# Linear attention of the first layer: products with q read from PSUM on VectorE, rows normalised on ScalarE

## The edit

VectorE multiplies both tiles' sums with q straight from PSUM, in halves of 8 heads; GpSimd's product is gone. ScalarE's copy of a half now waits for the product, and serves only as the carry. The sums lie in four banks of 4 heads in place of three of 6, 5 and 5. A norm's subtraction and division are done by ScalarE, a tile at a time (scale 1/std, bias -mean/std, the bias made by a small VectorE operation); VectorE then multiplies by the gain and adds the shift, each for two tiles at once. The order of work within a round changes on all four engines.

```diff
-HEADS_OF_BANK = (6, 5, 5)
+HEADS_OF_BANK = 4
...
-        hT_ps, oT_ps, y_ps = s.psum("l0_hT_ps", [P, 2, 256]), s.psum("l0_oT_ps", [P, 2, 256]), s.psum("l0_y_ps", [P, 2, 256])
-        proj_ps, cum_ps = s.psum("l0_proj_ps", [P, 2, 512]), s.psum("l0_cum_ps", [P, 3, 512])
+        turn_ps, y_ps = s.psum("l0_turn_ps", [P, 2, 2, P]), s.psum("l0_y_ps", [P, 2, 256])
+        hT_ps, oT_ps = turn_ps[:, 0], turn_ps[:, 1]
+        proj_ps, cum_ps = s.psum("l0_proj_ps", [P, 2, 512]), s.psum("l0_cum_ps", [P, H0, 512 // HEADS_OF_BANK])
...
+        def sums_of(heads):
+
+            return cum_ps[:, heads, 0:V0 * D0]
...
@@ gpsimd
...
-                def attend(n, par):
-                    cum_done.wait(pool, 6 * n + 6)
-                    sums_done.wait(pool, 2 * n)
-                    dst, sums, q = products(1, par)
-                    prod_done[1].mark(pool.tensor_tensor(dst, sums, q, ALU.mult))
...
                         rotate(n + 1, (b + 1) % 2)
-                        multiply(n + 1, (b + 1) % 2, [0])
-                    attend(n, b % 2)
-                    if in_range(i, b + 1, RING):
-                        multiply(n + 1, (b + 1) % 2, [1])
...
@@ scalar
...
+                def normalise(k, n, src):
+                    rstd_done[k].wait(act, n + 1)
+                    for t in range(2):
+                        last = act.activation(scaled[:, k, t, :], src[:, t, :], ACT.Identity, bias=shifted[:, k, t:t + 1],
+                                              scale=rstd[:, k, t:t + 1])
+                    scaled_done[k].mark(last)
...
-                    for k in range(BANKS):
-                        heads, width = bank(k)
-                        cum_ps_done.wait(act, 6 * n + 3 * t + k + 1)
-                        cum_done.mark(act.copy(cum[:, t, heads].rearrange("p h m d -> p (h m d)"), cum_ps[:, k, 0:width]))
+
+                    for k in range(2):
+                        prod_done.wait(act, 4 * n + 2 * t + k + 1)
+                        heads = slice(HALF * k, HALF * k + HALF)
+                        cum_done.mark(act.copy(cum[:, t, heads].rearrange("p h m d -> p h (m d)"), sums_of(heads)))
...
-                    sums(n, 0)
                     if in_range(i, b - 1, RING):
                         attended(n - 1)
+                    sums(n, 0)
                     if in_range(i, b + 2, RING):
                         root(0, n + 2)
                     if in_range(i, b + 1, RING):
                         rectify(n + 1, (b + 1) % 2)
-                    sums(n, 1)
+                    if in_range(i, b + 2, RING):
+                        normalise(0, n + 2, xin[:, (b + 2) % RING])
+                    if in_range(i, b - 1, RING):
+                        root(1, n - 1)
                     if in_range(i, b + 2, RING):
                         turn(n + 2)
                     if in_range(i, b - 1, RING):
-                        root(1, n - 1)
+                        normalise(1, n - 1, x1)
+                    sums(n, 1)
                     if in_range(i, b + 2, RING):
                         project(n + 2, b % 2)
                     if in_range(i, b - 1, RING):
                         root(2, n - 1)
+                        normalise(2, n - 1, normed)
...
@@ tensor
...
+                    for half in range(2):
+                        cum_done.wait(pe, 4 * n + 2 * t + half - 2 + 1)
+                        for k in range(BANKS // 2 * half, BANKS // 2 * half + BANKS // 2):
+                            pe.matmul(sums_of(heads_of(k)), upto_sb[:, :], kv[:, par, t, heads_of(k)].rearrange("p h m d -> p h (m d)"),
+                                      start=True, stop=False)
+                            last = pe.matmul(sums_of(heads_of(k)), last_sb[:, :],
+                                             cum[:, 1 - t, heads_of(k)].rearrange("p h m d -> p h (m d)"), start=False, stop=True)
+                        cum_ps_done.mark(last)
...
                     sums(n, 0, b % 2)
                     if in_range(i, b - 1, RING):
                         attended(n - 1)
+                        output(n - 1)
                     sums(n, 1, b % 2)
-                    if in_range(i, b - 1, RING):
-                        output(n - 1)
...
@@ vector
...
-                    def scale(self):
-                        mv_done[self.k].wait(dve, self.n + 1)
-                        for t in range(2):
-                            last = dve.scalar_tensor_tensor(scaled[:, self.k, t, :], self.src[:, t, :], mv[:, self.k, t, 0:1],
-                                                            mod(self.gain), ALU.subtract, ALU.mult)
-                        self.had = steps.mark(last)
-
                     def invert(self):
                         std_done[self.k].wait(dve, self.n + 1)
-                        self.had = steps.mark(dve.reciprocal(rstd[:, self.k, :], std[:, self.k, :]))
+                        steps.wait(steps.mark(dve.reciprocal(rstd[:, self.k, :], std[:, self.k, :])))
+                        rstd_done[self.k].mark(dve.scalar_tensor_tensor(shifted[:, self.k, :], mv[:, self.k, :, 0], -1.0,
+                                                                        rstd[:, self.k, :], ALU.mult, ALU.mult))
 
                     def finish(self, dst, shift):
 
-                        steps.wait(self.had)
-                        for t in range(2):
-                            last = dve.scalar_tensor_tensor(dst[:, t, :], scaled[:, self.k, t, :], rstd[:, self.k, t:t + 1],
-                                                            mod(shift) if isinstance(shift, int) else shift[:, t, :],
-                                                            ALU.mult, ALU.add)
-                        return last
+                        scaled_done[self.k].wait(dve, self.n + 1)
+                        steps.wait(steps.mark(dve.tensor_tensor(scaled[:, self.k], scaled[:, self.k], two(mod(self.gain)), ALU.mult)))
+                        return dve.tensor_tensor(dst, scaled[:, self.k], two(mod(shift)) if isinstance(shift, int) else shift, ALU.add)
...
-                def product(n, par):
-                    cum_done.wait(dve, 6 * n + 3)
-                    dst, sums, q = products(0, par)
-                    prod_done[0].mark(dve.tensor_tensor(dst, sums, q, ALU.mult))
+                def product(n, t, par):
+                    for k in range(2):
+                        cum_ps_done.wait(dve, 4 * n + 2 * t + k + 1)
+                        heads = slice(HALF * k, HALF * k + HALF)
+                        q = qk[:, par, t, 0:D].rearrange("p (h d) -> p h d", d=D0)[:, heads]
+                        prod_done.mark(dve.tensor_tensor(prod[:, t, heads], sums_of(heads).rearrange("p h (m d) -> p h m d", d=D0),
+                                                         q.unsqueeze(2).to_broadcast([P, HALF, V0, D0]), ALU.mult))
 
                 def reduce(n, t):
-                    prod_done[t].wait(dve, n + 1)
+                    prod_done.wait(dve, 4 * n + 2 * t + 2)
                     sums_done.mark(dve.tensor_reduce(nd[:, t], prod[:, t], AX.X, ALU.add))
...
                     steps.start(n * (A + B1 + B2 + C) + 2 * A + B1 - (C if has_c else 0) - (0 if has_b1 else A))
+                    product(n, 0, b % 2)
                     if has_a:
                         norm0 = Norm(0, n + 2, xin[:, (b + 2) % RING], M0_SCALE)
                         x_in[(b + 2) % RING].wait(dve, 32 * (i + (b + 2) // RING) + 32)
@@ -706,44 +703,42 @@
                         turned_at = turn(n + 1, (b + 1) % 2)
                     if has_a:
                         norm0.mean()
-                        norm0.scale()
                     if has_b1:
                         rotate(n + 1, turned_at)
                     if has_a:
                         norm0.invert()
-                        hT_ps_done.wait(dve, n + 2)
-                        h_done.mark(norm0.finish(h, M0_SHIFT))
                     if has_c:
                         norm1, norm2 = Norm(1, n - 1, x1, M0_SCALE2), Norm(2, n - 1, normed, M0_GAIN2)
-                    product(n, b % 2)
-                    if has_c:
                         y_ps_done.wait(dve, n)
                         gated_at = steps.mark(dve.tensor_tensor(x1[:, :, :], y_ps[:, :, 0:D], two(mod(M0_GATE)), ALU.mult))
+                        add_x(n - 1, (b - 1) % RING, gated_at)
+                        norm1.stats()
+                    if has_a:
+                        hT_ps_done.wait(dve, n + 2)
+                        h_done.mark(norm0.finish(h[:, :, :], M0_SHIFT))
+                    if has_c:
+                        norm1.mean()
                     reduce(n, 0)
                     if has_c:
-                        add_x(n - 1, (b - 1) % RING, gated_at)
-                        norm1.stats()
-                        norm1.mean()
-                        norm1.scale()
+                        norm1.invert()
+                    product(n, 1, b % 2)
+                    if has_c:
```

(62 more changed lines are left out.)

## The program it belongs to

```python
h = layernorm(x) * (1 + ca) + sa
q, k, v = h @ wq, h @ wk, h @ wv            # 16 heads of 8
Q, K = relu(rope(q)), relu(rope(k))
kv_cumsum = cumsum(einsum('blhd,blhm->blhdm', K, v), axis=1)
k_cumsum = cumsum(K, axis=1)
num = einsum('blhd,blhdm->blhm', Q, kv_cumsum)
den = einsum('blhd,blhd->blh', Q, k_cumsum)
x = x + ga * ((num / (den + EPS)) @ wo)
h = layernorm(x) * (1 + cb) + sb
x = x + gb * (layernorm(h + outs) * ln_g + ln_b)
# outs is the routed attention; its capacity is 8 // 16 = 0 rows a head here, so outs is zero
```

## Where the time went without the edit

| | before |
|---|---|
| time, median of 3 | 3275.36 us (3273.02 to 3275.45) |
| profiled execution | 3270.99 us, span 3269.2 us |
| granted TensorE clock, mean | 0.945 |
| busy: TensorE, VectorE, ScalarE, GpSimd | 2828.9, 2418.3, 1374.5, 887.4 us |

### One profiled run, no edit

The page is one execution under the profiler, slowest core; times in us unless marked ns, Lnnn a source line. Parts: engine busy times, 40 slices in busy tenths (PEclk is TensorE's granted clock), DMA queues, the critical chain, the costliest instruction groups (busy, mean ns, idle before and its releaser), DMA issues. The chain is left out here.

```text
span 3269.2 us, 91992 instructions
## 1 busy us (share of the span) xinstructions
PE 2828.9 (87%) x37618; PEld 2435.9 (75%) x37618; DVE 2418.3 (74%) x5212; ACT 1374.5 (42%) x3000; POOL 887.4 (27%) x920
## 2 busy tenths in 40 slices
PE   4777767289999999999999999999999985888876
PEld 2433334179999999999999999999999885787632
DVE  5999999577677677767767767776776644777499
ACT  2333333133444454444444445445444433555344
POOL 3656566201112112111111211211111111222266
PEclk8888888699999999999999999999999998989899
DMA  2100000300000000000000000000000002111133
GB/s 57 29 24 26 24 26 27 73 5 7 7 12 7 7 9 11 7 7 12 7 7 12 7 7 9 11 7 7 12 7 7 9 6 89 39 39 39 42 97 85
DMA packets 104353, 75.39 MB, mean 23 GB/s; under 512 B 8384, under 2 KB 101312, under 8 KB 103872
## 3 DMA queue, kind: packets, MB, share of 16 engines
q1 hardware_dynamic: 104000, 70.19, 7.5%
HBM read 48.21 MB, written 21.95 MB: 21 GB/s over the span
## 5 line engine op out<-in xcount | busy, mean ns | idle before, releaser
L1253 DVE TENSOR_TENSOR l_v<-l_ring,l_ks 64x512 f32<-64x512 f32 x1024 | 705.9, 689 | 453.3 <-PE l_ring L1115 439.7
L1113 PE MATMUL l_ring<-l_hT_hi,l_w_hi 128*128 128x256 f32 x3072 | 896.6, 292 | 19.5 <-DVE l_v L1253 10.5
L1035 ACT ACTIVATE l_qa<-l_ring 64x512 f32<-64x512 f32 x1024 | 637.7, 623 | 621.4 <-PE l_ring L1115 612.4
L1114 PE MATMUL l_ring<-l_hT_lo,l_w_hi 128*128 128x256 f32 x3072 | 859.4, 280 | 1.1 <-issue 1.1
L1115 PE MATMUL l_ring<-l_hT_hi,l_w_lo 128*128 128x256 f32 x3072 | 859.3, 280 | 0.0
L1005 POOL TENSOR_TENSOR l_qa<-l_qa,l_rden 128x384 f32<-128x384 f32 (+1 forms) x320 | 279.1, 882 | 1329.9 <-DVE l_rden L1265 938.3
L1113 PEld LDWEIGHTS l_ring<-l_hT_hi,l_w_hi 128*128 128x128 f32 x3072 | 578.0, 188 | 57.6 <-DVE l_qa L1267 19.8
L1114 PEld LDWEIGHTS l_ring<-l_hT_lo,l_w_hi 128*128 128x128 f32 x3072 | 579.0, 188 | 1.6 <-issue 1.6
L1115 PEld LDWEIGHTS l_ring<-l_hT_hi,l_w_lo 128*128 128x128 f32 x3072 | 578.8, 188 | 0.0
L1158 PE MATMUL l_o_ps<-l_qa,l_wo 64*128 64x128 f32 x8192 | 492.9, 272 | 1.9 <-DVE l_qa L1267 1.9
L1158 PEld LDWEIGHTS l_o_ps<-l_qa,l_wo 64*128 64x128 f32 x8192 | 469.0, 186 | 18.6 <-issue 2.1
(11 more groups left out here) (213 smaller groups left out, 3497.5 us busy)
## 6 DMA issues: line engine op xcount, KB each, us to landing
l_staged<-L_wqkv SPq DMA_DIRECT2D x32, 192.0 KB, 2.4
l_x<-x SPq DMA_DIRECT2D x64, 64.0 KB
x<-l_y SPq DMA_DIRECT2D x64, 64.0 KB
l_h<-x SPq DMA_DIRECT2D x64, 64.0 KB
l_xres<-x SPq DMA_DIRECT2D x64, 64.0 KB
l_wo<-L_wo SPq DMA_DIRECT2D x2, 2048.0 KB, 18.3
x<-l_xres SPq DMA_DIRECT2D x64, 64.0 KB
fa_x<-x SPq DMA_DIRECT2D x64, 64.0 KB
```

What stands on the lines that cost most here:

```text
L1035: last = act.activation(qa[half(ab), :, heads_of(u, par), :].rearrange("p t c s -> p c t s"), ps, ACT.Relu, scale=SCALE)
L1113: pe.matmul(ps[:, c], w_hi[:, cols], hi, start=True, stop=False)
L1114: pe.matmul(ps[:, c], w_hi[:, cols], lo, start=False, stop=False)
L1253: last = dve.tensor_tensor(v[half(ab), :, heads_of(u, par), :].rearrange("p t c s -> p c t s"), ps, scale, ALU.mult)
```

## Expected

VectorE was taken to set the pace: +0.7 us unblocked work a round, blocking 4.5 to 5 in place of 5.5 us, 0.2 us dependent steps, so +0.25 us a round, +8 us over 32 rounds: 3283 us, range 3250 to 3308.

## Timing with the edit

Faster: a run takes 0.55% less time than it did.

The changed kernel takes 3255.64 us (median of 4, 3250.46 to 3259.54) where the kernel before takes 3275.40 us (3273.02 to 3275.59): 19.8 us less, ratio 0.9945 with a 95% interval of 0.9933 to 0.9957. The profiled execution took 3256.56 us, span 3253.7 us, 15.5 us less than before.

What follows compares the result with a forecast made beforehand.

Steps and rivals of the forecast that it cites:

- The account of the kernel before: Before the change: VectorE sets the pace, 17.76 us a round, about 5.5 us of it blocking while GpSimd works.
- The step that failed: VectorE in a round after the change: blocking estimated at 4.5 to 5 us in place of 5.5.
- the addition of x and the two steps for h: On VectorE, falling into GpSimd's back-to-back multiplications of both tiles (about 4.4 us): about 3.5 us stay blocked.
- the slower case: The addition of x on VectorE loses its race against GpSimd's first product: 0.9 us a round; slower overall had chance 0.48.
- the last addition for y: On VectorE at the end of the round: meets the weight split, 1 us more blocking.
- VectorE's added work: Net unblocked work on VectorE, operations added against operations removed: +0.7 us a round.
- dependent steps: New dependent steps in a round: 0.2 us added.
- the twelve operations removed: Removed from VectorE in a round: twelve operations of about 0.31 to 0.35 us, 3.9 us.
- the six two-tile ones: Added on VectorE in a round: six two-tile operations at 0.42 us, 2.5 us.
- the bias steps: Added on VectorE in a round: three tiny operations estimated at 0.15 us each, 0.45 us.
- The way named for the other side: Blocking shrinks with GpSimd's work, 5.5 to 3.9 us; round 17.1 us, kernel about 3254 us; faster overall had chance 0.37.

## Review

### Why the prediction missed

The forecast was 3283 us, slower by 8 us; the kernel took 3255.6 us against 3275.4 us. The side was wrong. The account of the kernel before held: VectorE sets the pace of layer 0, and about 5.2 us of a 17.7 us round (5.5 by the forecast) is VectorE held up by GpSimd. "Held up" or "blocked" means the time by which an operation of VectorE exceeds what it takes with GpSimd idle, 425 ns for a two-tile operation. The means below are over 20 rounds in the middle of layer 0, where a round takes 17.93 us before and 17.32 us after.

**The main cause.** VectorE is held up by GpSimd for 3.4 us a round after the change and 5.2 us before, and that 1.8 us outweighs the added work. The two steps for y were held up 1.7 us a round before and are free after, the addition of x 0.7 us and free after; the two subtract-and-scale steps of the second norm, held up 2.8 us before, are gone. Against that the two steps for h, free before, are now held up 3.2 us, and the sine product of the rotation 0.2 us. That the steps for y came free hangs on two things together: the products with q read PSUM, and GpSimd's split of the weights and its rotation run beside just these products. With the products reading SBUF instead, VectorE's order and operations otherwise unchanged and ScalarE's copies moved earlier to feed them, the kernel took 3303.2 us, 47.6 us more: the pair of products of tile 0, beside GpSimd, went from 1.42 to 3.22 us, while the pair of tile 1, with GpSimd idle, took 1.43 us against 1.42. With the weight copy moved earlier on ScalarE, so that GpSimd's split met other VectorE operations, it took 3271.9 us, 16 us more, and the gain was all but gone. These losses are conditions for the gain and not shares of it: together they are far more than 19.8 us.

**The step that failed: blocking of 4.5 to 5 us where 3.4 was measured.** The forecast had the addition of x and the two steps for h held up by 3.5 us together beside GpSimd's two multiplications (and named the addition's losing its race as the slower case). Measured, 1.3 + 1.85 = 3.2 us, all on the steps for h (1.76 and 2.28 us against 0.42 us unhindered), with the addition of x free (425 ns, 1165 before). That was nearly right. It then had the last addition for y meet the weight split at the end of the round, for 1 us. Measured, that addition takes 425 ns, unhindered. It starts at 314.90 us, together with the split, and gets in first; what follows it on VectorE are the products from PSUM, which take 1.42 us a pair with GpSimd at work or idle. The forecast estimated the race of that one step and left out how much of GpSimd's remaining work lies under the products: before, the same 2.3 us of GpSimd work blocked the two steps for y for 1.7 us.

**The rest of the sum.** VectorE's added work was put at 0.7 us a round, with 0.2 us for dependent steps. With blocking of 4.5 to 5 in place of 5.5 us, these terms give -0.1 to +0.4 us a round, and the forecast took +0.25: its side hung on the blocking. A middle round is 0.6 us shorter with 1.8 us less blocked, so that work and waits together added about 1.2 us and not 0.9: VectorE's busy time outside the blocking grew by 1.1 us a round, its idle time by 0.14 us (0.60 to 0.74 us). Of the 1.1 us the traces place 0.85: the twelve operations removed took 3.7 us and not 3.9, the six two-tile ones take 2.55 us, the bias steps 0.48 us, the products 1.5 us more than before; the last 0.2 us is not placed. The added work was thus put 0.4 us too low and the blocking after the change 1.1 to 1.6 us too high; the second error is the larger.

**The way named for the other side** gave 3254 us, within 2 us of the time, by letting blocking shrink with GpSimd's busy time (10.3 to 7.5 us a round by the forecast, 11.1 to 7.8 us measured), to 3.9 us. Its number was near, its reason was not, and the nearness is luck: with 2.35 us more of GpSimd multiplication a round in the changed kernel, the kernel took 3268.6 us, 0.33 us a round more, where this reason asks for 1 us or more; the extra work fell mostly beside a summation that GpSimd does not block. GpSimd's missing product is still worth something, 13 us by this run.

**Each half alone is slower than before.** With the products from PSUM alone (norms back on VectorE, in the new order) the kernel took 3282.6 us, 8.6 us more than before; with the new norms alone, in an order near the old one, 3301.6 us, 27.6 us more. In the first, ScalarE had no passes to make, GpSimd's split came earlier, and l_o and the denominator were blocked for 0.85 us a round. In the second, VectorE waited 2.1 us a round for ScalarE and its product from SBUF was held up by 2 us. Together, ScalarE's passes push GpSimd's split back to where the products from PSUM run, and the new order has other VectorE work in hand while those passes run: VectorE stood idle 1.5 us in 20 rounds before the steps that follow them. What the new order is worth without either half is not shown.

**What the forecast left out beside the rounds.** The profiles differ by 15.5 us: 16.8 us less in the 31 rounds, 8.6 us more to fill and drain the pipeline, 7.3 us less in layer 1, whose code is the same. The fill is longer where ScalarE makes the passes: the first attention output came at 61.8 us before, 68.1 us after, 67.2 us with the new norms alone and 60.5 us with the products from PSUM alone. The 7.3 us of layer 1 are not the change's by anything shown here: its VectorE and TensorE work is equal within 4 us, the granted clock rounds to 0.97 in both, and with the changed kernel's sum of tile 0 moved ahead of the steps for h, layer 1 took 2636.2 us, between the 2639.0 us before and the 2631.7 us after. So some 8 us of the profiles' 15.5 us are layer 0's own, net of fill and drain; the mechanism in the rounds is what the runs show, and why the rest of the 19.8 us is there stays open.

### What to carry to other kernels

Where VectorE sets the pace beside a working GpSimd, list which VectorE operations have two inputs in SBUF and which GpSimd instruction each of them meets; place operations with an input in PSUM, summations and statistics beside GpSimd's work. GpSimd's busy time alone does not tell the loss: one more multiplication of 2.35 us a round beside a summation cost 0.33 us a round, and no more work at all, only the split and rotation (2.3 us) started about 2.5 us earlier, cost 0.52 us. An operation moved off the pacing engine pays only when the order covers its round trip, and an operation that looks movable may be covering such a trip already: with the sum of tile 0 moved into the blocked time, 1.1 us a round of blocking went, 0.8 us of waiting for ScalarE's square root came, and the round was 0.2 us shorter.

### What the runs showed of the hardware

VectorE gets in at the border between two GpSimd instructions that follow each other without a gap. In the changed kernel GpSimd's two multiplications run from 302.39 us for 4.49 us; the first step for h (layer 0's first normalised rows; 0.42 us unhindered) starts at 303.09 and ends at 304.85 us, 0.28 us behind the first multiplication, and the second step ends at 307.17 us, 0.29 us behind the second. The insertion costs GpSimd little: its shortest multiplication takes 2.18 us and its longest 2.35 us.

The hold-up goes both ways. In the kernel before, GpSimd's first multiplication of a round started 0.19 us after VectorE's product from SBUF (1.35 us) and took 3.19 us; with the products from PSUM it takes 2.18 us.

A tiny operation is held up like a large one: the bias step, 128x2 elements with both inputs in SBUF, takes 160 ns in the changed kernel, and took 1.03 us in the kernel with the new norms alone where it started under GpSimd's rotation (420 ns on average there).

The denominator step, one input in SBUF, was held up too with the products from PSUM alone: 428 ns beside GpSimd's split, against 188 ns in the changed kernel, where GpSimd is idle then. The page "SBUF — State Buffer" of the Trainium skill, section "Who interferes with whom", counts tensor_scalar among the operations that, where their operands allow it, can enter a two-port mode and then contend with GpSimd; the trace agrees with the hold-up, though it does not show the mode.

ScalarE's normalising pass over 128x128 elements, with scale and bias from SBUF, took about 480 ns, more than its copy of 128x256 elements from PSUM (373 ns):

```profile
L458 ACT ACTIVATE l_scaled<-l_x,l_shifted,l_rstd x40: 477/478/494, 215.8 to 378.3; 128x128 f32<-128x128 f32 x40
```
